# Attention on one Trainium2 chip: key, query and value projections made between attention's key tiles, two heads at a time in the two row halves of TensorE

## The chip, the cores and the metric

The kernel runs as one program on all 8 cores of a Trainium2 chip. Four batches of 4096 tokens are shared out: each core holds one batch's 4096 tokens for keys and values and produces the output for 2048 of them. The metric is the device time in microseconds of the slowest core.

## The reference, cut to what matters

```
x = x + layernorm(attn(layernorm(x)))          # 16 heads of 64, width 1024, no mask
x = x + layernorm(ffn(layernorm(x)))
attn: qkv = x @ qkv_w.T + qkv_b;  q, k, v per head
      out = softmax(q k^T / 8) v;  out @ proj_w.T + proj_b
ffn:  router (top 2 of 8 experts), 2 integration steps with shared and expert
      networks of hidden width 64, a halting gate, then a refining network
      1024 -> 2048 -> 1024 with exact gelu
```

The change touches only the first normalization, the projections to q, k and v, and attention up to the transposing of `proj_w`. Everything after that is the same code in both kernels.

## The kernel before, in words

All matmuls are bfloat16. Each engine runs its own written-out list of instructions; semaphores are the only order between them. PSUM has 8 banks of 128 x 512 float32. The program is a row of blocks; all engines meet at the end of each. Three matter here.

**First stage** (`pre_*`, lines 265 to 575). Eight chunks of 512 tokens. Per token tile of 128: SyncE loads `xt`, VectorE takes the statistics (L431, L436), ScalarE normalizes to `xn` (L524), TensorE transposes (L345), VectorE copies to `XnT` (L445). Per chunk TensorE then makes 8 units of keys, 8 of queries (first four chunks only) and 8 of values, each unit being 8 matmuls with all 128 rows and 512 columns into one of four banks (L394, L397). VectorE takes keys and values out (L470, L477), ScalarE the queries (L554). ScalarE squares keys and queries (L532) and TensorE sums the squares per head (L370), for an upper bound of the scores. Keys, queries and values are written to DRAM.

**Attention** (`att_*`). Heads run one after another, each with two blocks of 1024 queries and 32 key tiles of 128. A head's keys, queries and values come back from DRAM (`load_head`). Row 64 of `KTa` holds ones and row 64 of `QTa` the negative bound, so the scores matmul has 65 rows (L706) and the exponent needs no bias. Scores of 128 keys by 512 queries go three at a time to three banks; ScalarE takes the exponent of 128 x 1536 (L755) to `Abuf`; TensorE multiplies with the values, whose 65th column of ones yields the denominator (L723), so 64 + 1 of the 128 columns are used. The order on TensorE is values of group n, then scores of group n + 4. At a block's end VectorE copies the sums out (L777), a row goes through DMAs to be inverted and broadcast, and VectorE scales the result into `OT` (L783). GpSimd meanwhile loads and prepares weights for the later stages. At the end TensorE transposes `proj_w` (L745).

**The rest** (from L786): output projection, second normalization, and the ffn.

## Time and profile before

| | us |
|---|---|
| three runs: median (lowest to highest) | 2497.51 (2426.47 to 2650.64) |
| the profiled execution, its own time | 2418.26 |
| its span on the slowest core (cores 2400.3 to 2416.7) | 2416.7 |
| TensorE busy | 2120.6 (88%) |
| ScalarE busy | 1637.3 (68%) |
| VectorE busy | 1017.7 (42%) |
| GpSimd busy | 277.1 (11%) |

The busy shares are means over stages with different limits, and TensorE's busy time counts pipelined matmuls as filled, so the table alone does not tell the bound. All durations below are from this one execution on its slowest core. A matmul's recorded time is from its start to its end and overlaps the next one's; what it costs in a row of matmuls is read from start to start.

### The profile page before, as it was taken

How to read it: one execution, taken by the hardware profiler on the slowest of the kernel's cores; microseconds unless marked ns; L12 is line 12 of the kernel's file. 1: busy time of each engine (PE TensorE's matmuls, PEld its weight loads, DVE VectorE, ACT ScalarE, POOL GpSimd, SP SyncE). 2: the span in 40 equal slices, each digit the busy share in tenths (PEclk: the TensorE clock that was granted, in tenths of full speed). 3: DMA queues.
4: the chain of work that ended last, by engine and by line, in shares of the span. 5: the costliest groups of instructions: out<-in, count | busy, mean ns of one | idle time of the engine just before them, and what ended most of it. 6: DMA issues, size and time to landing. Idle time of an engine off the chain costs nothing. (4 is left out here: it accounts for less than half of the span.)

```text
span 2416.7 us, 35587 instructions; the slowest of 8 cores (2400.3 to 2416.7 us)
## 1 busy us (share of the span) xinstructions
PE 2120.6 (88%) x11253; PEld 1053.9 (44%) x11344; DVE 1017.7 (42%) x1432; ACT 1637.3 (68%) x1832; POOL 277.1 (11%) x317
## 2 busy tenths in 40 slices
PE   4999996999999999999999865888979797989875
PEld 3444442444444444444444433463636363645533
DVE  6433652000001000001000566677595959596870
ACT  1344334999999999999999445656556556655542
POOL 1200000110011110000000230001121202021212
PEclk9999997999999999999999987989999999999988
DMA  8995754333332222222110471023545444363546
GB/s 183 136 161 100 131 73 101 72 75 84 84 78 62 62 62 45 49 45 45 32 32 10 138 244 58 18 80 111 170 140 166 140 131 160 113 200 105 184 157 209
DMA packets 192241, 256.42 MB, mean 106 GB/s; under 512 B 80112, under 2 KB 110832, under 8 KB 191040
## 3 DMA queue, kind: packets, MB, share of 16 engines
q1 hardware_dynamic: 143536, 216.67, 33.6%
q0 software_dynamic: 48528, 37.47, 9.7%
q8 instruction: 101, 1.65, 0.3%
q14 instruction: 76, 0.62, 0.1%
HBM read 228.18 MB, written 50.59 MB: 115 GB/s over the span
## 5 line engine op out<-in xcount | busy, mean ns | idle before, releaser
L755 ACT ACTIVATE Ab<-pf 128x1536 bf16<-128x1536 f32 (+1 forms) x683 | 922.8, 1525 | 21.2 <-PE pf L723 16.9
L706 PE MATMUL pf<-QTa,KTa 65*128 65x512 bf16 x2048 | 556.3, 380 | 29.7 <-DMA QTa<-C 17.6
L723 PE MATMUL pf<-Ab,Vb 128*65 128x512 bf16 x2048 | 554.6, 380 | 10.8 <-DVE Osb L777 10.8
L1257 ACT ACTIVATE T<-pf 128x512 f32<-128x512 f32 x480 | 261.5, 605 | 106.7 <-PE pf L1090 41.6
L723 PEld LDWEIGHTS pf<-Ab,Vb 128*65 128x65 bf16 x2048 | 226.1, 111 | 242.7 <-issue 23.8
L706 PEld LDWEIGHTS pf<-QTa,KTa 65*128 65x128 bf16 x2048 | 160.0, 96 | 336.4 <-issue 246.4
L777 DVE COPY Osb<-pf 65x1024 f32<-65x1024 f32 x32 | 39.1, 1221 | 601.3 <-PE pf L723 601.3
L1153 PE MATMUL pf<-ring,hrT 128*128 128x512 bf16 x510 | 137.8, 396 | 50.3 <-DMA ring<-s_fw 49.3
L394 PE MATMUL pf<-XnT,wT 128*128 128x512 bf16 x748 | 178.2, 382 | 3.3 <-DVE XnT L445 1.3
L1085 PE MATMUL pf<-CW,HL 128*128 128x512 bf16 x458 | 138.6, 412 | 19.5 <-ACT T L1257 17.5
L532 ACT ACTIVATE sqt<-Kst 128x512 bf16<-128x512 bf16 x64 | 40.3, 629 | 155.9 <-DVE Kst L470 144.3
L1090 PE MATMUL pf<-CW,HG 128*128 128x512 bf16 x466 | 134.6, 392 | 0.9
L1001 PE MATMUL pf<-intT,ring 128*128 128x256 bf16 x1024 | 116.2, 275 | 13.3 <-ACT intT L1227 8.4
L783 DVE TENSOR_TENSOR OT<-Osb,rb 64x1024 bf16<-64x1024 f32 x32 | 39.0, 1218 | 192.2 <-DMA rb<-s_rc 192.2
L397 PE MATMUL pf<-wT,XnT 128*128 128x512 bf16 x500 | 114.8, 379 | 1.7 <-DVE wT L445 1.3
L394 PEld LDWEIGHTS pf<-XnT,wT 128*128 128x128 bf16 x768 | 74.4, 98 | 87.8 <-issue 4.8
L1001 PEld LDWEIGHTS pf<-intT,ring 128*128 128x128 bf16 x1024 | 100.2, 99 | 27.6 <-issue 15.5
L1153 PEld LDWEIGHTS pf<-ring,hrT 128*128 128x128 bf16 x512 | 48.9, 99 | 121.6 <-issue 69.3
L1257 ACT ACT_TABLE_LOAD x64 | 82.1, 1283 | 14.9 <-PE pf L1082 14.0
L1597 POOL TENSOR_TENSOR FO<-FO,XB 128x1024 f32<-128x1024 f32 x16 | 70.7, 4420 | 154.1 <-ACT FO L1296 154.1
L1085 PEld LDWEIGHTS pf<-CW,HL 128*128 128x128 bf16 x480 | 48.5, 103 | 87.2 <-issue 42.8
L1210 ACT ACTIVATE hrT<-pf,fb_pp 128x256 bf16<-128x256 f32 x128 | 52.8, 471 | 48.3 <-PE pf L1001 48.2
(228 smaller groups left out, 2483.3 us busy)
## 6 DMA issues: line engine op xcount, KB each, us to landing
ring<-s_fw SPq DMA_DIRECT2D x384, 256.0 KB, 5.0
xt<-xb SPq DMA_DIRECT2D x32, 512.0 KB, 15.5
s_v<-Vst SPq DMA_DIRECT2D x8, 1040.0 KB, 15.7
Vb<-s_v SPq DMA_DIRECT2D x16, 520.0 KB, 7.6
s_kt<-Kst SPq DMA_DIRECT2D x8, 1024.0 KB, 9.4
KTa<-s_kt SPq DMA_DIRECT2D x16, 512.0 KB, 7.0
rb<-s_rc SPq DMA_DIRECT2D x32, 256.0 KB, 4.5
f2f<-fw SPq DMA_DIRECT2D x16, 512.0 KB, 6.6
```

Source lines behind the costliest of these rows:

```text
L394: mm = t.matmul(bank(u % 4), wTv[:, kc, e0:e0 + 128], XnTv[:, c & 1, kc, :], start=kc == 0, stop=kc == 7)
L397: mm = t.matmul(bank(u % 4), XnTv[:, c & 1, kc, (v // 2) * 128:(v // 2 + 1) * 128], wTv[:, kc, 2048 + (v % 2) * 512:2560 + (v % 2) * 512], ...
L706: mm = t.matmul(bank(u % 6), KTa[bi][0:65, kt * 128:(kt + 1) * 128], QTa[bi][0:65, q0:q0 + 512], start=True, stop=True)
L723: mm = t.matmul(bank(6 + hf)[0:65, :], Vbv[:, kt, :], Abuf[n % 4][:, u % 3 * 512:u % 3 * 512 + 512], start=kt == 0, stop=kt == 31)
L755: a.activation(out=Abuf[n % 4][:, 0:w], in_=bank(3 * (n % 2), 3)[:, 0:w], func=AF.Exp, scale=0.125) \
L1001: mm = t.matmul(ps, weights(kc), rhs[kc], start=kc == 0, stop=kc == last)
L1085: t.matmul(ps, HLv[it][:, c, tok], CWv[:, c, cols], start=c == 0, stop=False)
L1090: mm = t.matmul(ps, HGv[it][:, c, tok], CWv[:, c, cols], start=False, stop=c == 3)
L1153: mm = t.matmul(bank(4 + hf), hrTv[:, i, b * 128:(b + 1) * 128], ring[:, base + hf * 512:base + hf * 512 + 512], start=False, stop=i == 15)
L1210: a.activation(out=dst, in_=pf[0:parts, tile_at[n]:tile_at[n] + 256], func=AF.Gelu, bias=bias) \
L1257: a.activation(out=TS[slot][:, hf * 512:(hf + 1) * 512], in_=bank(n % 4), func=func) \
L1597: q.tensor_tensor(FO[B % 2], FO[B % 2], XB, ALU.add)
```

## The change: what it does

- Nothing of q, k and v goes to DRAM. The first stage normalizes and transposes all 4096 tokens into one resident `XnT` and makes only head pair 0's keys and queries and head pairs 0 and 1's values. VectorE's statistics run two chunks ahead of the units, ScalarE's normalization one chunk ahead, and ScalarE, not VectorE, copies the transposed tokens out.
- Attention runs by head pairs j = 0 to 7. A step p is one key tile of 128 keys by 512 queries for both heads: 1024 steps. The two heads of a pair lie in partitions 0 to 63 and 64 to 127. A matmul here has 64 rows: its tile in the array is 64 x 128, placed at row 0 or row 64, in turns, and the two of a pair write different banks. The values matmul of a step is split by keys into row halves too: first each half into one head's bank, then crossed (`values_first`, `values_second`), with 64 columns of values and 64 of ones.
- A step's exponent is 128 x 1024 with a bias per partition read from `nshift`; the bound now comes from plain sums of squares over 64 rows.
- The keys and queries of head pair j + 1 are fed between scores and values of pair j's steps; the values of two later pairs at once, 16 units over the steps of two pairs (pairs 2 and 3 in the steps of 0 and 1, and so on): a unit K, Q or V is 16 pieces of two 64-row, 256-column matmuls, four pieces a step. N units are the sums of squares, W units and P units are 8 transposes of weights. All units use banks 6 and 7, so a unit's first piece waits for VectorE to have taken the previous one out (`v_e`); its ninth waits for TensorE's own eighth (`t_cr`).
- The denominator comes out on 64 partitions and is inverted as 128 x 8; the transposing of `proj_w` is fed into the last head pair's steps.

The core of the diff:

```diff
-    s_qt = spill("s_qt", [8, 128, TOK], BF16)
-    s_kt = spill("s_kt", [8, 128, S], BF16)
-    s_v = spill("s_v", [16, 128, 2080], BF16)
...
-    wT = nxt("wT", 8 * 3072, BF16)
-    XnT = nxt("XnT", 2 * 8 * 512, BF16)
-    Kst = nxt("Kst", 2 * 8 * 512, BF16)
-    Qst = nxt("Qst", 8 * 512, BF16)
-    Vst = nxt("Vst", 2 * 4 * 1040, BF16)
...
+    XnT = nxt("XnT", 8 * S, BF16)
+    wkq = nxt("wkq", 8 * 256, BF16)
+    wv = nxt("wv", 8 * 256, BF16)
...
+    OT = nxt("OT", 8 * TOK, BF16)
+    Kp = [nxt("Kp%d" % i, S, BF16) for i in range(2)]
+    Qp = [nxt("Qp%d" % i, TOK, BF16) for i in range(2)]
+    VP = place[0]
+    Vp = nxt("Vp", 4 * 32 * 192, BF16)
+    AB = place[0]
+    Abuf = [nxt("Ab%d" % i, 1024, BF16) for i in range(4)]
+    wst = [nxt("wst%d" % i, 1024, BF16) for i in range(2)]
+    Ssum = nxt("Ssum", 1024, F32)
...
+    units, first_of, weight_order = [], [0], []
+    def queue_unit(kind, j, i):
+        if kind in ("WK", "WQ", "WV", "P"):
+            weight_order.append(len(units))
+        units.append((kind, j, i))
+    for c in range(8):
+        if c == 0:
+            queue_unit("WK", 0, 0)
+            queue_unit("WV", 0, 0)
+            queue_unit("WV", 1, 0)
+            queue_unit("WQ", 0, 0)
+        queue_unit("K", 0, c)
+        queue_unit("V", 0, 2 * c)
+        queue_unit("NK", 0, c)
+        if c < 4:
+            queue_unit("Q", 0, c)
+        queue_unit("V", 0, 2 * c + 1)
+        if c < 4:
+            queue_unit("NQ", 0, c)
+        first_of.append(len(units))
+    for j in range(7):
+        jv = j // 2 * 2 + 2
+        queue_unit("WK", j + 1, 0)
+        queue_unit("WQ", j + 1, 0)
+        for i in range(13):
+            if i < 12:
+                queue_unit("K" if i < 8 else "Q", j + 1, i % 8)
+            if i in (1, 2) and j % 2 == 0 and jv < 8:
+                queue_unit("WV", jv + i - 1, 0)
+            if 3 <= i < 11 and jv < 8:
+                queue_unit("V", jv, j % 2 * 8 + i - 3)
+            if i >= 1:
+                queue_unit("NK" if i <= 8 else "NQ", j + 1, (i - 1) % 8)
...
+    def unit_pieces(n):
+        return 16 if units[n][0] in ("K", "Q", "V") else 1
+
+    fed = {}
+
+    def spread(j):
+        at_step = 0
+        for n in range(first_of[8 + j], first_of[9 + j]):
+            for k in range(0, unit_pieces(n), 4):
+                fed[j, at_step] = (n, k, min(k + 4, unit_pieces(n)))
+                at_step += 1
+            if units[n][0] in ("NK", "NQ") and n + 1 < first_of[9 + j]:
+                at_step += 1
+        assert at_step <= 126, at_step
+    for j in range(7):
+        spread(j)
+    for k in range(8):
+        fed[7, 12 * k + 12] = (first_of[15] + k, 0, 1)
...
+        def piece(n, k):
+            kind, j, i = units[n]
+            if k == 0 and n >= 1:
+                t.wait_ge(sem["v_e"], n)
...
+            elif kind in ("K", "Q"):
+                c0, kc = (0 if kind == "K" else 128), k % 8
+                if k == 8:
+                    t.wait_ge(sem["t_cr"], cross_no[n] + 1)
+                for r in range(2):
+                    s = (k // 8 + r) % 2
+                    mm = t.matmul((lo, hi)[s][:, 0:256], wkqv[64 * r:64 * r + 64, kc, c0:c0 + 128],
+                                  XnTv[64 * r:64 * r + 64, kc, i * 512 + s * 256:i * 512 + s * 256 + 256],
+                                  start=k == 0, stop=k == 15)
+                if k == 7:
+                    mm.then_inc(sem["t_cr"], 1)
+                if k == 15:
+                    mm.then_inc(sem["t_u"], 1)
...
+            else:
+                m = square_no[kind[1], j, i]
+                t.wait_ge(sem["v_sq"], m + 1)
+                for r, ps in ((0, lo), (64, hi)):
+                    mm = t.matmul(ps, onesb[r:r + 64, :], sqt[m % 2][r:r + 64, :],
+                                  start=True, stop=True)
+                mm.then_inc(sem["t_u"], 1)
...
-        def scores(n):
-            if n >= 2:
-                t.wait_ge(sem["a_exp"], n - 1)
-            for u in range(3 * n, min(3 * n + 3, NU)):
-                h, q0, kt = u // 128, (u // 64) % 2 * 1024 + u % 2 * 512, u // 2 % 32
-                bi, use = h & 1, h // 2 + 1
-                if u % 128 == 0:
-                    if h < 2:
-                        t.wait_ge(sem["v_kone"], h + 1)
-                    t.wait_ge(sem["d_K%d" % bi], 16 * use)
-                    t.wait_ge(sem["d_Q%d" % bi], 32 * use)
-                mm = t.matmul(bank(u % 6), KTa[bi][0:65, kt * 128:(kt + 1) * 128],
-                              QTa[bi][0:65, q0:q0 + 512], start=True, stop=True)
-            mm.then_inc(sem["t_qk"], 1)
+        def scores(p):
+            j, qb, kt = p // 128, p // 32 % 4, p % 32
+            if p >= 2:
+                t.wait_ge(sem["a_exp"], p - 1)
+            if p % 128 == 0:
+                t.wait_ge(sem["v_e"], made(j))
+            for a in range(2):
+                mm = t.matmul(bank(2 * (p % 2) + a), Kp[j % 2][64 * a:64 * a + 64, kt * 128:(kt + 1) * 128],
+                              Qp[j % 2][64 * a:64 * a + 64, qb * 512:(qb + 1) * 512], start=True, stop=True)
+            mm.then_inc(sem["t_qk"], 1)
+        def values(p, turn):
+            j, kt = p // 128, p % 32
+            for r in range(2):
+                a = (p + turn + r) % 2
+                mm = t.matmul(bank(4 + a), Vpw[64 * r:64 * r + 64, j % 4, kt, 64 * a:64 * a + 128],
+                              Abuf[p % 4][64 * r:64 * r + 64, a * 512:(a + 1) * 512],
+                              start=kt == 0 and turn == 0, stop=kt == 31 and turn == 1)
+            return mm
+        def values_first(p):
+            t.wait_ge(sem["a_exp"], p + 1)
+            if p % 32 == 0 and p > 0:
+                t.wait_ge(sem["v_s"], p // 32)
+            values(p, 0).then_inc(sem["t_av1"], 1)
+        def values_second(p):
+            t.wait_ge(sem["t_av1"], p + 1)
+            values(p, 1).then_inc(sem["t_av"], 1)
...
+        for c in range(8):
+            t.wait_ge(sem["a_tr"], 4 * c + 4)
+            for i in range(4):
+                for n in quarter(c, i):
+                    for k in range(unit_pieces(n)):
+                        piece(n, k)
+                if c < 7:
+                    token_tile(4 * c + 4 + i)
+        t.wait_ge(sem["g_ones"], 4)
+        scores(0)
+        scores(1)
+        for p in range(NP):
+            if p % 32 != 0:
+                values_first(p)
+            if p + 2 < NP:
+                scores(p + 2)
+            if (p // 128, p % 128) in fed:
+                n, k0, k1 = fed[p // 128, p % 128]
+                for k in range(k0, k1):
+                    piece(n, k)
+            if p % 32 == 0:
+                values_first(p)
+            values_second(p)
...
-            w = 512 * min(3, NU - 3 * n)
-            a.activation(out=Abuf[n % 4][:, 0:w], in_=bank(3 * (n % 2), 3)[:, 0:w], func=AF.Exp, scale=0.125) \
-                .then_inc(sem["a_exp"], 1)
+            a.activation(out=Abuf[p % 4], in_=bank(2 * (p % 2), 2), func=AF.Exp, scale=0.125,
+                         bias=nshift[:, p // 32:p // 32 + 1]).then_inc(sem["a_exp"], 1)
...
+        def center(c):
+            v.wait_ge(sem["a_rs"], c + 1)
+            if c > 0:
+                v.wait_ge(sem["a_xn"], 4 * c)
+            v.drain()
+            v.scalar_tensor_tensor(nm, mvv[:, :, 0], -1.0, rs, ALU.mult, ALU.mult).then_inc(sem["v_nm"], 1)
...
+            elif kind in ("K", "Q"):
+                dst = (Kp if kind == "K" else Qp)[j % 2][:, i * 512:(i + 1) * 512]
+                bias = qkvb_pp[:, 8 + j:9 + j] if kind == "K" else qkvb_pp[:, j:j + 1]
+                v.tensor_scalar(dst.rearrange("p (b n) -> p b n", b=2), bank(6, 2).rearrange("p (b n) -> p b n", b=2)[:, :, 0:256], bias,
+                                None, ALU.add) \
+                    .then_inc(sem["v_e"], 1)
+                m = square_no[kind, j, i]
+                if m >= 2:
+                    v.wait_ge(sem["t_u"], square_sum[m - 2] + 1)
+                v.wait_ge(sem["v_e"], n + 1)
+                v.tensor_tensor(sqt[m % 2], dst, dst, ALU.mult).then_inc(sem["v_sq"], 1)
+            elif kind == "V":
+                slots = slice(j % 4, j % 4 + 2)
+                v.tensor_copy(Vpv[:, slots, 2 * i, 0:3:2, :], bank(6)[:, 0:256].rearrange("p (s a c) -> p s a c", s=2, a=2))
+                v.tensor_copy(Vpv[:, slots, 2 * i + 1, 0:3:2, :],
+                              bank(7)[:, 0:256].rearrange("p (s a c) -> p s a c", s=2, a=2)).then_inc(sem["v_e"], 1)
+            else:
+                dst = km[:, 2 * i:2 * i + 2] if kind == "NK" else qm[:, 2 * i:2 * i + 2]
+                v.tensor_reduce(dst, bank(6, 2).rearrange("p (b n) -> p b n", b=2), AX.X, ALU.max).then_inc(sem["v_e"], 1)
...
+        def lift(s):
+            v.wait_ge(sem["t_av"], 32 * (s + 1))
+            if s > 0:
+                v.wait_ge(sem["v_na"], 2 * s)
+            v.tensor_copy(Ssum, bank(4, 2)).then_inc(sem["v_s"], 1)
...
-            v.tensor_copy(Osb[0:65, :], bank(6, 2)[0:65, :]).then_inc(sem["v_on"], 1)
+        for p in range(NP):
+            if (p // 128, p % 128) in fed:
+                n, k0, k1 = fed[p // 128, p % 128]
+                if k1 == unit_pieces(n):
+                    unit(n)
+            if p >= 32 and p % 32 == 4:
+                invert(p // 32 - 1)
+            if p >= 32 and p % 32 == 13:
+                scale(p // 32 - 1)
+            if p >= 32 and p % 32 == 15:
+                place_out(p // 32 - 1)
+            if p % 32 == 31:
+                lift(p // 32)
```

How the order on TensorE moves. Before, in the middle of attention (`Ab` are exponents, `Vb` values, `KTa` and `QTa` keys and queries of one head):

```order
L723 MATMUL pf<-Ab_105,Vb_102 65x512 x3
L706 MATMUL pf<-QTa_100,KTa_98 128x512 x3
L723 MATMUL pf<-Ab_106,Vb_102 65x512 x3
L706 MATMUL pf<-QTa_100,KTa_98 128x512 x3
L723 MATMUL pf<-Ab_103,Vb_102 65x512 x3
L706 MATMUL pf<-QTa_100,KTa_98 128x512 x3
```

Now, in the middle of head pair 0 (L516 is a V unit's pieces, L527 an N unit, L503 a K unit's pieces):

```order
L546 MATMUL pf<-Ab_82,Vp 128x512 x2
L538 MATMUL pf<-Qp_76,Kp_74 128x512 x2
L516 MATMUL pf<-wv,XnT 128x256 x8
L546 MATMUL pf<-Ab_82,Vp 128x512 x2
L546 MATMUL pf<-Ab_79,Vp 128x512 x2
L538 MATMUL pf<-Qp_76,Kp_74 128x512 x2
L527 MATMUL pf<-sqt_87,onesb 128x512 x2
L546 MATMUL pf<-Ab_79,Vp 128x512 x2
L546 MATMUL pf<-Ab_80,Vp 128x512 x2
L538 MATMUL pf<-Qp_76,Kp_74 128x512 x2
L546 MATMUL pf<-Ab_80,Vp 128x512 x2
```

One exponent's scores and values (3 + 3 matmuls) were everything in a round; now a step has 2 + 2 + 2 matmuls of 64 rows, and in fed steps 8 of 256 columns or 2 of 512 more.

TensorE in the first stage, the waits shown, in one of the later chunks (L481 transposes of tokens, the other lines as above):

```order
L481 MATMUL pf<-identb,xn 128x128 [waits a_xn,a_tr]
L481 MATMUL pf<-identb,xn 128x128 x7
L503 MATMUL pf<-XnT,wkq 128x256 [waits a_tr,v_e]
L503 MATMUL pf<-XnT,wkq 128x256 x15
L503 MATMUL pf<-XnT,wkq 128x256 [waits t_cr]
L503 MATMUL pf<-XnT,wkq 128x256 x15
L481 MATMUL pf<-identb,xn 128x128 [waits a_xn,a_tr]
L481 MATMUL pf<-identb,xn 128x128 x7
L516 MATMUL pf<-wv,XnT 128x256 [waits v_e]
```

Where the stage before had 16 or 24 units a chunk in a ring of four banks, each unit here waits for the one before it to be taken out, with one token tile's transposes between most of them.

## Rows read from the trace of the kernel before

**Rows 1.** Stretches: length; PE, PEld, DVE, ACT, POOL busy us; clock; DMA share, GB/s.

```profile
395.00:1339.00 944.00, 921.28 (x4088) 385.18 (x4088) 81.90 (x93) 922.74 (x683) 70.17 (x59) 0.99 0.27 56
1350.00:2416.00 1066.00, 861.32 (x5303) 500.00 (x5360) 736.33 (x1005) 576.51 (x956) 176.43 (x208) 0.91 0.45 143
44.00:378.00 334.00, 318.87 (x1694) 154.42 (x1726) 165.96 (x279) 122.75 (x177) 20.15 (x28) 1.00 0.78 123
```

**Rows 2.** Timeline (start, length in us, instructions), attention in full flow.

```profile
599.60 6.95 ACT L755 ACTIVATE Ab<-pf 128x1536 bf16<-128x1536 f32 x5
601.97 0.81 PE L723 MATMUL pf<-Ab,Vb 128*65 128x512 bf16 x3
602.66 0.81 PE L706 MATMUL pf<-QTa,KTa 65*128 65x512 bf16 x3
```

**Rows 3.** Timeline, end of the first stage and start of attention.

```profile
374.61 0.69 DVE L477 TENSOR_TENSOR Vst<-pf,vbc 128x512 bf16<-128x512 f32 x1 [0.65 <-PE pf L397]
392.12 2.72 PE L706 MATMUL pf<-QTa,KTa 65*128 65x512 bf16 x6 [17.62 <-DMA QTa<-C]
394.93 2.79 ACT L755 ACTIVATE Ab<-pf 128x1536 bf16<-128x1536 f32 x2
```

**Rows 4.** Timeline, end of attention.

```profile
1317.76 21.17 ACT L755 ACTIVATE Ab<-pf 128x1536 bf16<-128x1536 f32 x16
1348.72 1.22 DVE L783 TENSOR_TENSOR OT<-Osb,rb 64x1024 bf16<-64x1024 f32 x1 [5.21 <-DMA rb<-s_rc]
```

**Rows 5.** Timeline, ScalarE: 512 columns with a bias from SBUF, then without.

```profile
122.53 0.67 ACT L554 ACTIVATE Qst<-pf,qkvb_pp 128x512 bf16<-128x512 f32 x1
123.10 0.67 ACT L532 ACTIVATE sqt<-pf,qkvb_pp 128x512 bf16<-128x512 f32 x1
1465.45 1.08 ACT L1227 ACTIVATE MK<-pf 128x512 bf16<-128x512 f32 x2 [0.35 <-PE pf L1054]
```

**Rows 6.** Timeline, TensorE: matmuls of 256 and of 8 columns.

```profile
1457.78 1.26 PE L1001 MATMUL pf<-xfT,ew1b 128*128 128x256 bf16 x10
1458.88 0.19 PE L1044 MATMUL pf<-rw2b,h1T 128*128 128x8 bf16 x2
1458.93 0.17 PE L1046 MATMUL pf<-rb_r,row 128*128 128x8 bf16 x1
```

**Rows 7.** Timeline: transposes with their loads; units of keys, the copy, its reader.

```profile
309.56 0.65 PEld L345 LDWEIGHTS pf<-identb,xn 128*128 128x128 bf16 x8
309.77 0.61 PE L345 MATMUL pf<-identb,xn 128*128 128x128 bf16 x8
...
313.67 5.34 PE L394 MATMUL pf<-XnT,wT 128*128 128x512 bf16 x23
...
315.74 0.75 DVE L470 TENSOR_SCALAR Kst<-pf,qkvb_pp 128x512 bf16<-128x512 f32 x1 [1.10 <-PE pf L394]
...
316.64 0.63 ACT L532 ACTIVATE sqt<-Kst 128x512 bf16<-128x512 bf16 x1 [7.75 <-DVE Kst L470]
```

**Rows 8.** Costliest groups of the page: busy, mean ns of one, idle before and releaser.

```profile
L755 ACT ACTIVATE Ab<-pf 128x1536 bf16<-128x1536 f32 (+1 forms) x683 | 922.8, 1525 | 21.2 <-PE pf L723 16.9
L777 DVE COPY Osb<-pf 65x1024 f32<-65x1024 f32 x32 | 39.1, 1221 | 601.3 <-PE pf L723 601.3
```

**Rows 9.** Timeline: the fourth token tile's statistics end, the first normalization.

```profile
19.86 0.21 DVE L436 BATCH_NORM_AGGREGATE mv<-bst 128x2 f32<-128x12 f32 x1
22.92 1.24 ACT L524 ACTIVATE xn<-xt,nm,rs 128x1024 bf16<-128x1024 f32 x1 [0.87 <-DVE nm L441]
```

**Rows 10.** ScalarE by line: normalizing a token tile; copying a transposed tile from PSUM.

```profile
L524 ACT ACTIVATE xn<-xt,nm,rs 128x1024 bf16<-128x1024 f32 x32 | 39.2, 1232 | 44.9 <-PE pf L345 44.0 <-DVE nm L441 0.9
L905 ACT ACTIVATE hxT<-pf 128x1024 bf16<-128x1024 bf16 x16 | 16.0, 1005 | 1.3 <-DMA s_xfT<-hxT 1.3
```

**Rows 11.** Busy time of short stretches, as rows 1: loading at the start, then thinner matmul work.

```profile
20.00:40.00 20.00, 7.38 (x64) 6.34 (x64) 6.30 (x11) 4.93 (x6) 3.16 (x6) 1.00 0.87 197
1400.00:1450.00 50.00, 26.97 (x167) 14.17 (x170) 30.44 (x53) 19.13 (x18) 15.17 (x43) 0.78 0.74 234
```

More of the change, by code:

```diff
@@ L14 @@
 TOK = 2048
-QS = 1024
 NG = 8
@@ L147, in build_nc @@
+    AB = place[0]
+    Abuf = [nxt("Ab%d" % i, 1024, BF16) for i in range(4)]
+    wst = [nxt("wst%d" % i, 1024, BF16) for i in range(2)]
+    Ssum = nxt("Ssum", 1024, F32)
+    RB = place[0]
+    rb = nxt("rb", 512, F32)
+    sqt = [nxt("sqt%d" % i, 512, BF16) for i in range(2)]
+    iwbc = nxt("iwbc", 1024, F32)
+    f2f = nxt("f2f", 512, F32)
+    f2b = nxt("f2b", 512, BF16)
+    onesb = nxt("onesb", 128, BF16)
+    qm = nxt("qm", 12, F32)
     dn = nxt("dn", 8, F32)
     rc = nxt("rc", 8, F32)
-    iwbc = nxt("iwbc", 1024, F32)
@@ L295, in pre_sync @@
-    def pre_sync(e):
-        for rt in range(4):
+    NP = 1024
+    units, first_of, weight_order = [], [0], []
[18 more added lines that the diff above has]
+        first_of.append(len(units))
@@ new lines, in build_nc, with quarter, made, normed @@
+    for j in range(7):
+        spread(j)
+    for k in range(8):
+        fed[7, 12 * k + 12] = (first_of[15] + k, 0, 1)
+    def quarter(c, i):
+        lo, hi = max(first_of[c], 4), first_of[c + 1]
+        return range(lo + (hi - lo) * i // 4, lo + (hi - lo) * (i + 1) // 4)
+    def made(j):
+        return first_of[8 + j]
+    def normed(j):
+        return unit_no["NQ", j, 3] if j > 0 else unit_no["NK", 0, 7]
+    def weight_rows(n):
+        kind, j, i = units[n]
+        if kind == "P":
+            return proj_w[j * 128:(j + 1) * 128, :]
+        r = {"WQ": 0, "WK": 1024, "WV": 2048}[kind] + j * 128
+        return qkv_w[r:r + 128, :]
@@ L303, in pre_sync @@
-        for rt in range(4, 8):
-            e.dma_start(out=xt[:, rt * 1024:(rt + 1) * 1024], in_=xb[rt * 128:(rt + 1) * 128, :]) \
-                .then_inc(sem["d_xt%d" % rt], 16)
+            if rt == 1:
+                e.dma_start(out=qkvb_pp, in_=qkv_b.rearrange("(c p) -> p c", p=128),
+                            allow_slow_non_contiguous=True).then_inc(sem["d_bias"], 16)
+        for rt in range(8, 32):
+            e.wait_ge(sem["a_xn"], rt - 7)
+            e.dma_start(out=xt[:, (rt % 8) * 1024:(rt % 8 + 1) * 1024], in_=xb[rt * 128:(rt + 1) * 128, :]) \
+                .then_inc(sem["d_xt%d" % (rt % 8)], 16)
@@ new lines, in att_vector @@
+            if c < 6:
+                center(c + 2)
+        for p in range(NP):
+            if (p // 128, p % 128) in fed:
+                n, k0, k1 = fed[p // 128, p % 128]
+                if k1 == unit_pieces(n):
+                    unit(n)
+            if p >= 32 and p % 32 == 4:
[6 more added lines that the diff above has]
+                lift(p // 32)
@@ L786, in build_nc @@
+        invert(31)
+        scale(31)
+        place_out(31)
+        v.wait_ge(sem["a_sw"], 1)
+        v.tensor_scalar(swpp[:, 1:2], swpp[:, 0:1], -1.0, 1.0, ALU.mult, ALU.add)
     with nc.Block() as block:
```

769 lines of the change are left out of this document (300 added, 469 removed).

## The prediction, before the changed kernel was run

> **What bounds the kernel now.** I first read busy time by stretch [rows 1], because the page's shares are means over unlike stages. The first stage is TensorE's: it is busy 319 of 334 us there, at full clock. Attention has two engines near full: over 944 us ScalarE is busy 923 and TensorE 921. The timeline tells which sets the pace [rows 2]: five exponents of 1536 columns take 6.95 us, so (6.95 - 1.54) / 4 = 1.35 us from start to start, and sixteen at the end (21.17 - 1.15) / 15 = 1.33 [rows 4]. TensorE's three matmuls take 0.81 us, so (0.81 - 0.38) / 2 = 0.216 a matmul, and its six 1.30 us: 0.04 under ScalarE. ScalarE is the bound, with TensorE right behind. Between the stages there is a hole: the last values are copied at 374.6, the first scores wait 17.6 us for keys and queries from DRAM, and the first exponent starts at 394.9 [rows 3]. The last one ends at 1338.9 [rows 4]. So the profiled time of 2418.3 is 394.9 before the exponents, 944 of exponents and 1079.4 behind. The median shown, 2497.5, is 3% above this execution and the lowest run 0.3% above; my number is made against 2418.3.
>
> **The part behind.** Its code is unchanged. At the join, the exponent's end to the last scaling is 11 us now [rows 4] (copy, denominators out by DMA, invert, back by DMA, scale). It stays: copy and round trip are there still. The transposes of `proj_w` lay beside that chain, so moving them gains nothing at the end. 1079 stays.
>
> **The first stage.** What goes: 160 units down to 28, the hole, and every write to DRAM. What is left is latency, since all units use one pair of banks. A 256-column matmul with its own weights costs 0.110 us: ten from 1457.78 to 1458.88 [rows 6]. If the two row halves overlap fully (below), a unit of 16 pairs is 1.76. In its middle TensorE waits for itself: a record is about 0.165 longer than the matmul streams (0.38 against 0.216), and about 0.1 for the signal: 2.03. Then VectorE must take it out: drain 0.165, signal 0.18 (the eighth key matmul starts at 313.67 + 7 x 0.216 and is recorded 0.38 long, VectorE starts at 315.74), copy 0.75, signal 0.15 [rows 7]: 1.25. A K, Q or V unit is 3.28. An N unit is 0.22 + 0.50 of signals and drain + a reduction of 1024 columns, for which I take the copy of 1024 at 1.22 [rows 8]: 1.93. Chunks 0 to 3: 4 x 3.28 + 2 x 1.93 = 17.0; chunks 4 to 7: 3 x 3.28 + 1.93 = 11.8; together 115. Token transposes (0.6 for 8 [rows 7]) and VectorE's statistics lie in the waits. ScalarE needs 4 x (1.15 + 1.0) + 1 = 10 a chunk [rows 10], one chunk ahead, and is covered. The transfers, 32 tiles of 512 KB at 197 GB/s [rows 11], need 85 us and are covered. Ahead of it: the first normalization starts at 22.9 [rows 9] and four tiles through ScalarE take 9, so units start at 32. The first exponent comes at 32 + 115 + 1 = 148. Bounds: 120, where transfers and ScalarE set it; 167, where TensorE's clock falls. A stretch with TensorE 54% busy had a granted clock of 0.78 [rows 11], between the two levels of 1.2 and 2.4 GHz; in the first stage's full flow it was 1.00 [rows 1].
>
> **ScalarE's step.** Without a bias 512 columns cost 1.08 - 0.61 = 0.47, with one from SBUF 0.57 (122.53 to 123.10) [rows 5]. From 512 to 1536 columns the cost rises by (1.35 - 0.47) / 1024 = 0.86 ns a column. An exponent of 1024 columns with a bias: 0.57 + 0.44 = 1.01 us. 1024 of them are 1034, against 944 now: narrower exponents and the bias cost 90 us.
>
> **TensorE's step.** No row shows two 64-row matmuls side by side. The bounds of a pair are one matmul's cost and two. For the lower end: 8-column matmuls, each with fresh weights, start every 0.025 us [rows 6], and 128-column ones every (0.61 - 0.22) / 7 = 0.055 though a load is recorded at 0.098 [rows 7]. So issuing and loading alone don't fill 0.110 for two. I take the lower end. A plain step is 3 pairs of 512: 0.65, under ScalarE's 1.01. A fed one adds 4 pairs of 256: 0.65 + 0.44 = **1.09**, over it.
>
> A rule speaks against this. The Trainium skill (TensorE: Matmul & The Clock Gate, Part 3, The mechanism) says that a weight load overlaps a running matmul only when the row group differs. The trace disagrees: 24 key matmuls on the same 128 rows, each with its load, start every 0.216 us (5.34 for 24, one record missing) [rows 7]. By that rule every load of 0.098 would show, a fed step would be 1.77, and the sum about 2810.
>
> **Waits in attention.** A unit's first piece waits for the previous unit's copy. That comes 0.08 + 0.18 + 0.165 + 0.75 + 0.15, about 1.28 after the last piece's slot; values, values and scores cover 0.65 of it. Stall 0.63 at each V start and N unit; K after N has a free step between. Per head pair 0 to 5: 80 fed steps, 87.2; 9 stalls, 5.7; 12 N steps of 0.65 + 0.216 + 0.63 = 1.49, 17.9; on average 3 W steps of 0.65 + 0.44 + 0.63, 5.1; 33 empty steps at ScalarE's 1.01, 33.3. At a block's end ScalarE now idles 16.9 / 31 = 0.55 [rows 8]; it stays: 4 x 0.55 = 2.2. Sum 151.4; six make 908. Pair 6 has no values: 48 fed steps 52.3, 0.6, 17.9, 3.4, 66 empty 66.7, 2.2: 143. Pair 7: 128 x 1.01 + 8 x 0.08 + 2.2: 132. Exponents last **1183** us against 944. If no stall showed, 1096.
>
> **Sum.** 148 + 1183 + 1079 = 2410, against 2418: no change. The first stage gives 247, attention takes 239. SyncE's and GpSimd's queues: the 16 loads per head go; weights for later units are asked for two units ahead, and GpSimd's other work (70 of 944 us [rows 1]) leaves room, so they cost nothing; a late weight would stop TensorE at a W unit only.
>
> **Rivals.**
> 1. *The waits are mostly covered.* For: VectorE is lightly used in attention (82 of 944 us [rows 1]). Against: the stall is a chain of latencies, not load. With 1100 for the exponents and 125 for the start: 125 + 1100 + 1079 = **2304**, faster by 4.7%.
> 2. *Loads of the two halves queue up.* If the second half's load waits for the first's recorded end, a pair needs 2 x 0.098 = 0.196. It decides where that exceeds a matmul's streaming: not at 512 columns (0.216), but at 256 (0.110). For: the record. Against: the 0.055 above. 528 fed steps x 4 x 0.086 = 182, and 28 x 16 x 0.086 = 38 in the first stage: **2630**, slower by 9%.
> 3. *The halves don't overlap at all.* The change then doesn't do what it says. Plain steps 1.30, pieces 0.88: 1327 + 465 + 48 for N and W + 60 of stalls = 1900, start 197: **3176**.
> 4. *The first stage runs at the lower clock level.* Its 60 us of matmuls and transposes double: **2470**.
>
> For overlap itself the Trainium skill (same page, Measured speedup vs the span model) gives 3.07 times for four row tiles; read as a pair at 1.3 of one matmul, the time would be about 2616. No run here shows it.
>
> **Chances.** Forecast (own range 2350 to 2470) 0.42; rival 1 0.25; rival 2 0.20, which takes in the skill's 3.07 (0.08 of it); rival 3 0.06; the skill's rule on loads 0.03; rival 4 0.04. Two per cent is what a measurement of this kernel can tell: below 2370 or above 2467. Faster: 0.25 and 0.05 of the forecast's lower tail, 0.30. Slower: 0.20 + 0.06 + 0.03 + 0.03 of rival 4 and 0.03 of the upper tail, 0.35. Within: 0.35. The range goes from rival 1 to rival 2, 2290 to 2630; rivals 3, the rule on loads and the tails, under 0.2, are left out.
>
> **What would show it.** First exponent near 148 (120 and 167 the bounds). In plain steps exponents start 1.01 apart; in fed ones 1.09, with the two matmuls of a pair starting within 0.06 of each other and pairs of 256 every 0.11; 0.196 would be rival 2, 0.22 rival 3. ScalarE idle for TensorE near 0.5 at V and N units, VectorE's copy being the releaser. I am wrong if the step without feeding is not ScalarE's, or if VectorE's in-order waits for the denominators' DMAs stop its copies for long.

## The result

The changed kernel is slower by 3.4%: the ratio is 1.0336, with a 95% interval of 1.0307 to 1.0364. Its profiled execution took 2503.94 us against 2418.26. Its median, 2565.46, is higher because it holds executions in which a die ran at a lower clock; the ratio leaves these out.

| us | before | predicted | after |
|---|---|---|---|
| profiled execution | 2418.3 | 2410 | 2503.9 |
| first exponent starts | 394.9 | 148 | 206.4 |
| exponents last | 944.0 | 1183 | 1220.2 |
| behind them | 1079.4 | 1079 | 1077.3 |

The miss of 94 us is 58 in the first stage and 37 in attention, less 2 behind it.

The page of the changed kernel: its span, busy times, and the costliest groups (busy, mean ns of one, idle before and its main releaser).

```profile
span 2502.3 us, 50961 instructions; the slowest of 8 cores (2485.8 to 2502.3 us)
PE 2048.5 (82%) x17271; PEld 1189.5 (48%) x17328; DVE 1205.1 (48%) x1783; ACT 1736.8 (69%) x2063; POOL 338.8 (14%) x420
...
L640 ACT ACTIVATE Ab<-pf,nshift 128x1024 bf16<-128x1024 f32 x1024 | 1086.0, 1112 | 148.6 <-PE pf L538 144.3
L546 PE MATMUL pf<-Ab,Vp 64*128 64x512 bf16 x4096 | 684.9, 379 | 57.2 <-DVE Ssum L724 26.2
L503 PE MATMUL pf<-XnT,wkq 64*128 64x256 bf16 x3072 | 248.1, 284 | 57.7 <-ACT XnT L617 34.9
```

Line 640 answers to line 755 [rows 8]: its work went from 922.8 to 1086.0 us, and its wait for TensorE from 16.9 to 144.3. So two things grew in attention: ScalarE's own work, by 163 us, and its wait for TensorE, by 127.

The same stretches as in [rows 1], of the changed kernel: most of the first stage, then attention in full flow.

```profile
60.00:200.00 140.00, 88.74 (x1030) 62.13 (x1024) 69.05 (x136) 56.87 (x63) 0.00 (x0) 0.80 0.24 69
206.00:1340.00 1134.00, 1003.40 (x10228) 582.20 (x10224) 359.43 (x562) 1002.56 (x943) 128.78 (x167) 0.99 0.17 32
```

TensorE was busy 319 of 334 us in the first stage before; now it is busy 89 of 140, at a granted clock of 0.80 instead of 1.00. No engine is full there: the stage is a chain of waits. The steps of attention are as forecast. The timeline of four fed steps (start, length, instructions):

```profile
400.47 0.62 PE L503 MATMUL pf<-XnT,wkq 64*128 64x256 bf16 x8
400.81 4.29 ACT L640 ACTIVATE Ab<-pf,nshift 128x1024 bf16<-128x1024 f32 x4 [0.33 <-PE pf L538]
400.91 0.61 PE L546 MATMUL pf<-Ab,Vp 64*128 64x512 bf16 x4
401.34 0.40 PE L538 MATMUL pf<-Qp,Kp 64*128 64x512 bf16 x2
401.56 0.61 PE L503 MATMUL pf<-XnT,wkq 64*128 64x256 bf16 x8
...
402.64 0.62 PE L503 MATMUL pf<-XnT,wkq 64*128 64x256 bf16 x8
```

The pieces start 1.09 and 1.08 apart. Eight matmuls of 64 rows and 256 columns take 0.62 us where ten of 128 rows took 1.26 [rows 6]; two of 512 columns take 0.40, the length of one (0.38). The two row halves overlap fully, each with its own weights.

Two timelines hold what the forecast missed. The first unit of keys, and a later chunk's start:

```profile
29.75 2.37 ACT L611 ACTIVATE xn<-xt,nm,rs 128x1024 bf16<-128x1024 f32 x2 [0.47 <-DVE nm L679]
...
40.65 0.69 DVE L691 COPY wkq<-pf 128x1024 bf16<-128x1024 bf16 x1 [5.72 <-PE pf L494]
...
47.93 0.30 ACT L600 ACTIVATE rs<-mv,eps_pp 128x4 f32<-128x4 f32 x1 [10.38 <-DVE mv L672]
...
48.40 1.00 ACT L617 ACTIVATE XnT<-pf 128x1024 bf16<-128x1024 bf16 x1
...
49.66 1.89 PE L503 MATMUL pf<-XnT,wkq 64*128 64x256 bf16 x16 [9.12 <-ACT XnT L617]
...
116.35 0.30 ACT L600 ACTIVATE rs<-mv,eps_pp 128x4 f32<-128x4 f32 x1 [6.09 <-DVE mv L672]
116.83 1.00 ACT L617 ACTIVATE XnT<-pf 128x1024 bf16<-128x1024 bf16 x1
118.08 3.78 PE L503 MATMUL pf<-XnT,wkq 64*128 64x256 bf16 x32 [4.18 <-ACT XnT L617]
122.86 2.25 PE L516 MATMUL pf<-wv,XnT 64*128 64x256 bf16 x32 [0.45 <-DVE Kp L695]
128.10 3.69 PE L503 MATMUL pf<-XnT,wkq 64*128 64x256 bf16 x32 [0.93 <-DVE km L710]
```

In both places the copy of a chunk's last transposed tile (line 617) is ready, but stands on ScalarE behind the square root of the next chunk's variance (line 600), which waits for VectorE's statistics; TensorE waits for the copy. Then the unit of keys runs at the lower of the two levels: 3.78 us, against 2.25 for the unit of values behind it, which has 32 matmuls of the same size.

A block's start in attention:

```profile
1325.34 1.22 DVE L724 COPY Ssum<-pf 128x1024 f32<-128x1024 f32 x1 [6.52 <-PE pf L546]
...
1326.71 1.15 PE L546 MATMUL pf<-Ab,Vp 64*128 64x512 bf16 x6 [1.08 <-DVE Ssum L724]
...
1327.68 0.39 PE L538 MATMUL pf<-Qp,Kp 64*128 64x512 bf16 x2
...
1328.23 2.12 ACT L640 ACTIVATE Ab<-pf,nshift 128x1024 bf16<-128x1024 f32 x2 [1.12 <-PE pf L538]
```

TensorE waits 1.08 us for VectorE's copy with the next scores queued behind, and ScalarE runs dry for 1.12.

### The profile page after: what moved, and what is told of

It reads as the page before. It is cut to its first block and busy times, and to the rows that moved or that the text cites. A ratio compares the mean times of both kernels' runs of the same rounds, so it can differ in the third digit from the quotient of the medians.

```text
span 2502.3 us, 50961 instructions; the slowest of 8 cores (2485.8 to 2502.3 us)
## 1 busy us (share of the span) xinstructions
PE 2048.5 (82%) x17271; PEld 1189.5 (48%) x17328; DVE 1205.1 (48%) x1783; ACT 1736.8 (69%) x2063; POOL 338.8 (14%) x420
## 5 line engine op out<-in xcount | busy, mean ns | idle before, releaser
L640 ACT ACTIVATE Ab<-pf,nshift 128x1024 bf16<-128x1024 f32 x1024 | 1086.0, 1112 | 148.6 <-PE pf L538 144.3
L546 PE MATMUL pf<-Ab,Vp 64*128 64x512 bf16 x4096 | 684.9, 379 | 57.2 <-DVE Ssum L724 26.2
L538 PE MATMUL pf<-Qp,Kp 64*128 64x512 bf16 x2048 | 406.5, 378 | 2.9 <-ACT Ab L640 1.1
L546 PEld LDWEIGHTS pf<-Ab,Vp 64*128 64x128 bf16 x4096 | 245.6, 93 | 289.8 <-issue 269.0
L503 PE MATMUL pf<-XnT,wkq 64*128 64x256 bf16 x3072 | 248.1, 284 | 57.7 <-ACT XnT L617 34.9
L503 PEld LDWEIGHTS pf<-XnT,wkq 64*128 64x128 bf16 x3072 | 170.1, 98 | 152.8 <-issue 100.6
L516 PE MATMUL pf<-wv,XnT 64*128 64x256 bf16 x2048 | 157.3, 277 | 30.7 <-DVE Kp L695 14.7
L516 PEld LDWEIGHTS pf<-wv,XnT 64*128 64x128 bf16 x2048 | 110.2, 96 | 90.5 <-issue 62.3
L1081 PE MATMUL pf<-CW,HL 128*128 128x512 bf16 x458 | 137.2, 409 | 19.3 <-ACT T L1253 17.5
L538 PEld LDWEIGHTS pf<-Qp,Kp 64*128 64x128 bf16 x2048 | 122.2, 93 | 53.8 <-issue 11.9
L710 DVE TENSOR_REDUCE km<-pf 128x2 f32<-128x1024 f32 x64 | 78.3, 1224 | 32.5 <-PE pf L527 32.1
```

Of the source, the lines that this page charges most:

```text
L503: mm = t.matmul((lo, hi)[s][:, 0:256], wkqv[64 * r:64 * r + 64, kc, c0:c0 + 128], XnTv[64 * r:64 * r + 64, kc, i * 512 + s * 256:i * 512 + ...
L516: mm = t.matmul((lo, hi)[s][:, 0:256], XnTv[64 * r:64 * r + 64, kc, i * 256 + s * 128:i * 256 + s * 128 + 128], wvv[64 * r:64 * r + 64, kc ...
L538: mm = t.matmul(bank(2 * (p % 2) + a), Kp[j % 2][64 * a:64 * a + 64, kt * 128:(kt + 1) * 128], Qp[j % 2][64 * a:64 * a + 64, qb * 512:(qb ...
L546: mm = t.matmul(bank(4 + a), Vpw[64 * r:64 * r + 64, j % 4, kt, 64 * a:64 * a + 128], Abuf[p % 4][64 * r:64 * r + 64, a * 512:(a + 1) * 51 ...
L640: a.activation(out=Abuf[p % 4], in_=bank(2 * (p % 2), 2), func=AF.Exp, scale=0.125, bias=nshift[:, p // 32:p // 32 + 1]).then_inc(sem["a_e ...
L710: v.tensor_reduce(dst, bank(6, 2).rearrange("p (b n) -> p b n", b=2), AX.X, ALU.max).then_inc(sem["v_e"], 1)
```

## The experiments

All are edits of the changed kernel, each alone unless said. "Ratio" is to the kernel before, with its 95% interval; the changed kernel has 1.0336.

| | ratio | first exponent | exponents last |
|---|---|---|---|
| changed kernel | 1.0336 | 206.4 | 1220 |
| ScalarE's copy before the root | 1.0266 (1.0238 to 1.0294) | 185.9 | 1218 |
| inversion later | 1.0306 (1.0270 to 1.0342) | 207.3 | 1207 |
| exponent without bias | 1.0276 (1.0249 to 1.0302) | 204.5 | 1205 |
| units of 128 rows | 1.0610 (1.0569 to 1.0650) | 191.2 | 1292 |
| scores ahead at block start | 1.0291 (1.0238 to 1.0344) | 206.2 | 1210 |
| empty steps at V and N units | 1.0107 (1.0068 to 1.0147) | 206.7 | 1163 |
| first stage: all four edits | 1.0104 (1.0052 to 1.0156) | 149.9 | 1216 |
| all of it | 0.9899 (0.9822 to 0.9976) | 146.2 | 1153 |
| iotas first | 1.0309 (1.0286 to 1.0332) | 198.5 | 1220 |
| ring of banks | 1.0234 (1.0190 to 1.0277) | 175.0 | 1219 |
| ring, 128 rows | 1.0237 (1.0206 to 1.0268) | 168.1 | 1232 |
| all, no scores ahead | 0.9978 (0.9936 to 1.0020) | 146.4 | 1162 |

The times in the last two columns are of each profiled execution's slowest core, except for the two versions with everything, where they are of core 4 and core 0, whose clock was not disturbed.

**1. ScalarE copies the last transposed tile before it waits for the next statistics.**

```diff
+            turned(4 * c + 3)
...
-            turned(4 * c + 3)
```

> ScalarE copies a chunk's last transposed tile before it takes the next chunk's reciprocal deviations, not after. Theory (first stage): TensorE's wait at each chunk start (4.2 us, 7 times, 25.8 us) is that copy standing behind a wait of 6 us for VectorE's statistics, and the keys unit behind it then runs at the lower clock (3.78 us against 2.25). Taken away: first exponent at 206 - 26 - 7 x 1.5 = about 170, whole time shorter by 30 to 37 us. Rival (the stage is set by VectorE's copies and statistics, or by transfers): TensorE waits for something else at the same place, first exponent stays within 5 us of 206.

Its timeline at the first unit of keys, which now starts 9.9 us earlier:

```profile
36.01 1.02 ACT L617 ACTIVATE XnT<-pf 128x1024 bf16<-128x1024 bf16 x1 [0.45 <-PE pf L481]
39.79 3.93 PE L503 MATMUL pf<-XnT,wkq 64*128 64x256 bf16 x32 [0.94 <-DVE wkq L691]
46.24 0.30 ACT L600 ACTIVATE rs<-mv,eps_pp 128x4 f32<-128x4 f32 x1 [9.21 <-DVE mv L672]
```

The root still waits 9 us, but TensorE no longer does. The first exponent came 20.5 us earlier, where 36 were expected. TensorE's waits for line 617, from 30 us to the first exponent, in the changed kernel and then in this one:

```profile
PE pf L503 <- ACT XnT L617: 34.9, 8, 9.1
```
```profile
PE pf L503 <- ACT XnT L617: 9.6, 7, 1.4
```

25.3 us of waits went, and 8.5 came back as waits for ScalarE's normalization (line 611: 10.2 against 1.7). So the part of the theory on the order is confirmed. Its other part, that the units would then run at the upper clock level, is not: together the stage's 28 units are 17.5 us longer than at 2.25 each, against 19.1 before. The granted clock from 30 us to the stage's end was 0.85, against 0.83.

**2. The denominators' inversion later in a block** (steps 8, 17 and 19 instead of 4, 13 and 15).

```diff
-            if p >= 32 and p % 32 == 4:
+            if p >= 32 and p % 32 == 8:
```

> VectorE inverts the denominators at step 8 of the next block, scales at 17 and places at 19, instead of 4, 13 and 15. Theory: its in-order wait for the transfer of the denominators at step 4 (28 us in 13 waits, 42 us of lost steps in pairs 0 to 5) holds up the copies of units, and with them TensorE. Moved: exponents last 1220 - 35 = about 1185 us. Rival (the loss at a block's start is the copy of 1024 columns itself and the values waiting for it): under 8 us gained.

The wait it aims at, in the changed kernel, 206 to 1427 us (total, times, longest):

```profile
DVE rc L730 <- DMA dn<-Ssum: 27.9, 13, 6.4
```

Exponents last 13 us less: between the two expectations. This wait went from 27.9 to 10.0 us, and most of the difference reached ScalarE. VectorE's wait for the second transfer (line 734) grew from 31.7 to 58.5 us.

**3. The exponent without a bias.** The scale is 0.01 and nothing is subtracted, so the attention weights are not the reference's.

```diff
-            a.activation(out=Abuf[p % 4], in_=bank(2 * (p % 2), 2), func=AF.Exp, scale=0.125,
-                         bias=nshift[:, p // 32:p // 32 + 1]).then_inc(sem["a_exp"], 1)
+            a.activation(out=Abuf[p % 4], in_=bank(2 * (p % 2), 2), func=AF.Exp, scale=0.01).then_inc(sem["a_exp"], 1)
```

> The exponent has no bias operand and a scale of 0.01, so attention's weights are not the reference's; all else is done. Theory: the bias from SBUF is 0.1 us of the 1.01 us of a plain step, which ScalarE sets, and nothing of a fed step (1.084), which TensorE sets: plain steps at 0.91 to 0.93, fed ones unchanged, the whole shorter by 381 x 0.09 = 30 to 40 us. Rival (a plain step is set by the round from exponent to values to scores to exponent): plain steps stay at 1.01.

ScalarE's group by line, and a run of plain steps:

```profile
L640 ACT ACTIVATE Ab<-pf 128x1024 bf16<-128x1024 f32 x1023 | 1018.2, 1023 | 186.2 <-PE pf L538 158.4 <-PE pf L546 3.3 <-issue 1.4
```
```profile
1240.47 3.87 ACT L640 ACTIVATE Ab<-pf 128x1024 bf16<-128x1024 f32 x4
```

One exponent got 89 ns shorter (1112 to 1023), as [rows 5] said. A plain step got only 48 shorter: four take 3.87, so (3.87 - 1.02) / 3 = 0.95, where 1.01 was; over all plain steps the mean is 0.96. Starts alternate between 0.92 and 1.01 apart. So just under ScalarE's pace lies a second limit near 0.96 a step; with scores only two steps ahead, I take it to be the round trip from an exponent over the scores behind it to the exponent two steps on, but no run varied that. Fed steps stayed at 1.084. The gain was 15 us, where 30 to 40 were expected; 3 of the difference are block starts, each 0.09 longer than before.

**4. Units of 16 matmuls with all 128 rows,** same columns and same weights.

```diff
-                for r in range(2):
-                    s = (k // 8 + r) % 2
-                    mm = t.matmul((lo, hi)[s][:, 0:256], wkqv[64 * r:64 * r + 64, kc, c0:c0 + 128],
-                                  XnTv[64 * r:64 * r + 64, kc, i * 512 + s * 256:i * 512 + s * 256 + 256],
-                                  start=k == 0, stop=k == 15)
+                c0, kc, s = (0 if kind == "K" else 128), k // 2, k % 2
+                mm = t.matmul((lo, hi)[s][:, 0:256], wkqv[:, kc, c0:c0 + 128],
+                              XnTv[:, kc, i * 512 + s * 256:i * 512 + s * 256 + 256],
+                              start=kc == 0, stop=kc == 7)
```

> K, Q and V units are made of 16 matmuls of 128 rows and 256 columns instead of 16 pairs of 64 rows; scores and values stay in row halves. Same streaming time. Theory: TensorE drains when it goes between 64-row and 128-row matmuls, about 0.17 us each way, so a fed step grows from 1.084 to 1.3 or 1.4 us and the 528 of them cost 110 to 180 us, less what the first stage gains there (its transposes no longer switch, no crossing wait). Rival (a switch costs nothing): fed steps stay at 1.084, the first stage is shorter by 28 x 0.3 = 8 us and more where the clock stays up, the whole faster by 10 to 30 us.

Its timeline of one fed step:

```profile
399.94 0.61 PE L499 MATMUL pf<-XnT,wkq 128*128 128x256 bf16 x4
...
400.49 0.61 PE L533 MATMUL pf<-Ab,Vp 64*128 64x512 bf16 x4
400.93 0.38 PE L525 MATMUL pf<-Qp,Kp 64*128 64x512 bf16 x2
401.24 0.61 PE L499 MATMUL pf<-XnT,wkq 128*128 128x256 bf16 x4
```

The four matmuls take what eight of 64 rows took, 0.61, but the step is 1.30 instead of 1.08. What is new is the change of tile height, twice a step, 0.11 us each; whether the matmul or its weight load is held there, the run does not tell. The 64-row units were not the loss: beside 64-row scores and values they make attention 72 us shorter than full rows do, where 110 to 180 were expected.

**5. At a block's start the scores of step p + 3 go ahead of the values that wait for the copy.**

```diff
             if p % 32 == 0:
+                if p > 0:
+                    scores(p + 3)
                 values_first(p)
```

> At the first step of each block TensorE makes the scores of one more step before it waits for VectorE's copy of the sums; nothing else differs from the changed kernel. Theory: what a block's start costs (about 1.5 us, 31 times) is that TensorE stands in the wait for that copy with only two steps of scores made, where the kernel before had four groups of three banks; ScalarE then starves. With one more step ahead the exponents last 1220 - 31 x 1 = about 1190 us. Rival (the loss at a block's start is VectorE's wait for the denominators, which later inversion showed to be worth 13 us): under 8 us gained.

The exponents at a block's start in the plain steps came 1.00 and 1.99 apart instead of 2.23 and 1.01: the hole moved one step and lost 0.25. It gave 11 us, not 30: most of what a block's start costs stayed, so one more step of scores was not the cover that was missing, or not enough of it.

**6. An empty step ahead of each V unit that follows K or Q, and of each N unit,** as far as a head pair's spare steps go.

```diff
+            if spare > 0 and (units[n][0] in ("NK", "NQ") or (units[n][0] == "V" and units[n - 1][0] in ("K", "Q"))):
+                at_step += 1
+                spare -= 1
```

> The empty steps of a head pair are put ahead of each V and N unit (and behind most N units) instead of at the pair's end; nothing else differs from the changed kernel. Theory: a unit's first piece waits about 0.54 us for the copy of the one before it (V0 steps 1.62 us, N steps 1.51), and an empty step of 1.01, which ScalarE sets, covers that wait. V0 steps fall to 1.08, N steps to 1.01, the exponents last about 1220 - 60 = 1160 us. Rival (the wait only moves, as VectorE's copies come late for other reasons): under 20 us gained.

ScalarE's wait for the scores, 206 to 1427 us, in the changed kernel and then in this one:

```profile
ACT Ab L640 <- PE pf L538: 144.3, 197, 14.4
```
```profile
ACT Ab L645 <- PE pf L543: 87.2, 74, 14.4
```

57 us and 123 waits are gone; 58 came off the exponents, where 60 were expected. The stall that the prediction charged at 0.63 was real (an N step took 1.51 and now takes 1.01), and a table of steps that leaves room for VectorE's copy removes it.

**7. The first stage's units over three pairs of banks, with 128 rows; experiment 1; GpSimd's iotas ahead of its weight loads.**

```diff
+    def low_bank(n):
+        return 2 + 2 * (n % 3) if n < EARLY else 6
...
-            lo, hi = bank(6), bank(7)
+            lo, hi = bank(low_bank(n)), bank(low_bank(n) + 1)
```

> First stage only: units rotate over three pairs of banks and are made of 128-row matmuls, a chunk's last transposed tile is copied before the next reciprocals, and GpSimd makes its index tiles before it asks for weights. Theory: the first stage's 206 us are waits of one unit for the copy of the unit before, and matmuls at the lower clock behind each wait. Without the waits the granted clock there stays at 1.0 and the first exponent comes at 125 to 140 us, the whole shorter by 65 to 80. Rival (VectorE's statistics and copies, 90 us of work in a fixed order, or the transfers set it): the first exponent stays above 165 us.

Its stretch of 30 to 149 us, columns as [rows 1]:

```profile
30.00:149.00 119.00, 83.06 (x716) 64.04 (x716) 79.95 (x163) 65.94 (x73) 1.57 (x2) 0.90 0.38 108
```

56.5 us went, so the start stands at 149.9, next to the 148 that was forecast for the kernel that had none of this. Both expectations missed: it is later than 125 to 140, and the clock is 0.90 and not 1.0, but it is well under 165.

**8. Everything:** experiments 2, 5, 6 and 7 together.

> The four edits together: scores ahead at block starts, units spaced, the first stage as above, later inversion. If the losses are separate they add: 2504 - 25 - 60 - 70 - 13 = about 2335 us, 3 to 4% faster than the kernel before. If they share one cause (VectorE late), the sum is well short of that, about 2400.

It is 1.0% faster than the kernel before; the interval is clear of 1 but not by the 2% that a measurement of this kernel can tell. The expected 2335 was not reached: the executions behind the ratio took 2387, 2407 and 2417 us, near the rival's 2400, and core 4, the fastest, took 2368. Part of this is that the sum took off 168 us, most of it expected and not measured; the edits one by one gave 56.5 in the first stage and 13 + 11 + 58 = 82 in attention. On core 4 the first stage's gain is there, 60 us, and attention's is 67. But these 67 are nearly the spaced units alone: on core 4 the exponents last 1220 in the changed kernel, 1159 with experiment 6 and 1153 with everything. The later inversion and the scores ahead, worth 13 and 11 alone, add 6 on this core. The slowest core was another, as its list of cores shows:

```profile
core 3: 2415.6 us, clock 0.925
core 4: 2368.1 us, clock 0.953
```

In 150 to 300 us cores 2 and 3 had a clock of 0.81 and the other six 0.98 or 0.99. The kernel's time is that of core 3, 47 us above core 4. Why the clock fell on those and not on others no run tells.

**9. GpSimd's iotas ahead of the weight loads, alone.**

```diff
-        load_weights(0)
         g.iota(rowb, [[1, 128]], channel_multiplier=0, allow_small_or_imprecise_dtypes=True)
...
-        load_weights(1)
...
+        load_weights(0)
+        load_weights(1)
         load_weights(2)
```

> One of the three parts of the first-stage experiment alone: GpSimd makes its two iotas before it issues the first weight loads. The theory: in the changed kernel VectorE waits for the second iota until 21.09 us behind two issues of about 10 us each, and the first normalization starts at 29.75 instead of 22.9; so it comes back to about 23, the first exponent comes at 206.4 - 7 = 199.5, and the rest does not move: 1.034 - 0.003 = 1.031 of the kernel before. The rival: the first units wait for their weights, which are now asked for some 10 us later, and the first exponent moves by less than 2 us.

What VectorE waited for in the changed kernel, then the first normalization here:

```profile
21.09 0.35 DVE L660 TENSOR_SCALAR sselb<-sselb,pidx 128x512 bf16<-128x512 bf16 x1 [10.72 <-POOLq L408]
```
```profile
21.86 2.37 ACT L611 ACTIVATE xn<-xt,nm,rs 128x1024 bf16<-128x1024 f32 x2 [0.47 <-DVE nm L679]
```

The normalization starts 7.9 us earlier and so does the first exponent. Line 408 is GpSimd's drain: the iotas before it started at 10.79 and 11.33, but the issue of a weight load stands ahead of them, and the drain's signal comes only at 21.1.

**10. The ring of three bank pairs alone,** with 64-row matmuls (the diff of experiment 7).

> Another part of it alone: in the first stage the units rotate over three pairs of banks instead of one, with the matmuls still 64 rows high and with the wait in a unit's middle. If the single pair of banks is what sets a chunk's time, some 1.2 us go at each of 41 units, 50 us, less what then waits for ScalarE's normalization: a first exponent near 175. The rival: the chunk is set by ScalarE's and VectorE's order for the statistics, whose wait of 4.2 us at each chunk's start stays, and the units only move up against it: 190 to 200. Attention does not change in either.

The waits of 60 to 160 us:

```profile
PE pf L514 <- ACT XnT L628: 29.4, 6, 5.1
```

31.4 us went, what the first theory said. The units' waits for VectorE's copies are gone, and what is left of TensorE's waits is the one for ScalarE at each chunk's start, now 4.9 on average; so both mechanisms stood side by side.

**11. The ring, and 128 rows.**

> The same ring of three pairs, and the first stage's units made of 16 matmuls with all 128 rows, without the wait in their middle. From the sum of parts: 56.5 us with everything, less 20.5 for ScalarE's order and 7 for the start, leave 29, so a first exponent near 177, with the rows worth the part between this and the run with the ring alone; units should then take 1.8 us at the upper clock level. The rival, that the parts are not independent and ScalarE's order decides while it stands: within 5 us of the run with the ring alone.

The first exponent comes 6.9 us earlier than with the ring alone, and 9 earlier than expected. In the whole time it does not show: the fastest executions of the two took 2471.8 and 2471.1 us. The 1232 in the table is of core 6, whose clock was 0.935; on cores 0 to 5 the exponents last 1215 to 1219.

**12. All but the scores ahead.**

> The version with all changes, but without the scores issued ahead at a block's start. Alone those saved 11 us of exponents. If they still do, the time is about 2397 (0.994 of the kernel before), with exponents that last 1164 on an undisturbed core instead of 1153. The rival: once the V and N units are spaced, TensorE has enough slack at a block's start and the scores ahead give nothing, so exponents last within 4 us of 1153 and the time is that of the version with all, 0.990.

Inconclusive. Cores 0, 1, 6 and 7, whose clock was undisturbed in both versions, have exponents of 1162, 1165, 1159 and 1162 us; with the scores ahead they had 1161, 1157, 1156 and 1160. The difference is 2 to 3 us on three of them and 8 on core 1, nearer to the rival than to 11, and the intervals of the two ratios touch. Core 0 had 1162.5 with experiment 6 alone and has 1162.4 here, so beside the spaced units the later inversion gives nothing.

## Why the prediction was wrong

Step by step, as it was put:

- **The pace of a plain and of a fed step: right.** Exponents start 1.012 and 1.084 apart (medians) against 1.01 and 1.09. Rivals 2 and 3 and a pair at 1.3 of one matmul are out: matmuls of 256 columns go in pairs every 0.11. The Trainium skill (TensorE: Matmul & The Clock Gate, Part 3, The mechanism) says that a weight load overlaps running matmuls only when the row group differs. The traces disagree: a fed step takes 1.084 and not the 1.77 that was worked out for that rule, and in experiment 4, where all of a unit's loads are on the same 128 rows, four matmuls take 0.61, so these loads don't show either.
- **The stalls at V and N units: right, a little too dear.** N steps take 1.51 against 1.49, the first V step 1.62 against 1.72. Experiment 6 takes away 58 us of the 87 charged (1183 less 1096). The 1096 was itself too low by 12, as an N step without its stall takes ScalarE's 1.01 and not 0.87, 84 times. Rival 1, that they are covered, falls; it would have needed those empty steps.
- **The part behind, and the queues of SyncE and GpSimd in attention: right within 2 us** for the first, and right for the second: from 206 us on no W unit waits for its weights. W steps were charged 1.72. WV steps take 1.84, but two of them 3.57 and 4.59, where VectorE, behind its work on the denominators, is late with a copy of keys (line 695); each head pair's first two are dearer or cheaper, 2.2 and 1.31 in pairs 1 to 6, where the first has a block's start in it.
- **"A block's end ... it stays" at 0.55: wrong.** This step took over a wait whose cover the change had removed. Before, four groups of 1536 columns were ahead and the copy of 1.22 hid behind them; now two steps of 1024 are. A plain block start takes 2.23 instead of 1.01, a fed one 2.55 instead of 1.09: over 31 starts some 43 us against the 17 charged. That is 26 of the 37. That TensorE stands in this wait with the next scores behind it is what the timeline shows; that more work ahead would cover it is argued, as experiment 5 took back only 11.
- **VectorE's in-order wait for the denominators' DMAs** had been named as what would make the forecast wrong, and was charged nothing. It is 27.9 us in 13 waits, and moving it gave 13. With the 26 that comes to 39, against 37; the terms left over, W and V steps among them, are a few us each and of both signs.
- **"Units start at 32": wrong by 17.7.** The first came at 49.66: 7.9 from the iotas behind two weight loads (experiment 9), and 9.9 because the chunk's last copy stood behind the statistics of the next (experiment 1). The prediction counted what ScalarE has to do, not in which order it stands.
- **"ScalarE is covered", and VectorE's statistics "lie in the waits": wrong.** Chunks 0 to 3 took 22.9 each, (141.29 - 49.66) / 4, against 17.0, chunks 4 to 7 16.3 against 11.8: 42 in all, less 1 at the join. In it are TensorE's waits for line 617, 25.8 in seven:

```profile
ACT rs L600 <- DVE mv L672: 34.8, 6, 6.2
PE pf L503 <- ACT XnT L617: 25.8, 7, 4.4
```

- **The clock.** The forecast had all units at the upper level, and rival 4 doubled all matmul time for 60 us and got 0.04. It came out between: the granted clock from 60 to 200 us was 0.80. Seven of the eight units of keys took 3.8 to 3.9 us instead of 2.25, three of the four of queries 3.3 to 3.7, and those of values mostly 2.25. Together the 28 units are 19 us longer than at 2.25 each. With the 25.8 of waits that is 45, against the 42, as some of the waits that had been charged lie inside these. What links the two is open. In experiment 1 most of the waits went and the clock took nearly as much, 17.5; with the ring of banks it took 13, with all four edits 9 (each against the version's own shortest unit, 2.25 or, with 128 rows, 1.91). The bound of 167 took in a lower clock alone; ScalarE's order came on top.

Single edits in the first stage (7.9, 20.5, and 38.3 for ring and rows) sum to 66.7 and give 56.5 together, so they overlap by 10. The ring's 31 us are mostly no part of the miss: the prediction had charged the wait for the copy at each unit. They are what the forecast for the single pair of banks left on the table.

What the runs did not separate: what sets the second limit at 0.96 us a step, what makes the clock fall in the first stage, and how much of a block's start more work ahead would cover.

## What to carry to other kernels

When a change takes buffers away, every old stall "that stays" must be priced again by how much work is now ahead of it. For a stage in which no engine is full, write down each in-order engine's list for one round and follow which instruction stands behind which wait; a sum of busy times, or of one engine's waits, misses what a neighbour's order adds. A wait of half a microsecond that comes back at every unit can be removed by moving slots that are empty anyway: here that gave 58 us at no cost. And gains of single edits to one stretch are not to be added up: 82 us of them in attention were 67 together.
